# Another order of the first pass's stages on VectorE, ScalarE and TensorE in a gated cross-attention and mixture kernel

**Profile.** The page is one execution under the profiler, slowest core; times in us unless marked ns, Lnnn a source line. Parts: engine busy times, 40 slices in busy tenths (PEclk is TensorE's granted clock), DMA queues, the critical chain, the costliest instruction groups (busy, mean ns, idle before and its releaser), DMA issues.

```text
span 529.2 us, 12821 instructions
## 1 busy us (share of the span) xinstructions
PE 469.7 (89%) x3743; PEld 309.8 (59%) x3743; DVE 329.3 (62%) x1456; ACT 313.8 (59%) x782; POOL 195.9 (37%) x208
## 2 busy tenths in 40 slices
PE   1699999999998989996879999999995789999995
PEld 1355665666665655664427777777772356666663
DVE  4425788888788888887422323232333478888874
ACT  4568777777677677522124433343322789899984
POOL 3500215444445544565600000000008787878300
PEclk9999898988799999996779999999998789999999
DMA  4977233332222222240122434433224446666522
GB/s 111 235 182 183 90 104 112 94 104 81 84 90 85 90 72 80 68 142 31 45 66 60 111 91 118 119 99 83 79 76 109 101 121 157 145 172 164 153 61 79
DMA packets 83563, 56.18 MB, mean 106 GB/s; under 512 B 7811, under 2 KB 74790, under 8 KB 83526
## 3 DMA queue, kind: packets, MB, share of 16 engines
q1 hardware_dynamic: 76070, 47.29, 31.9%
q0 software_dynamic: 7456, 8.43, 7.0%
HBM read 26.07 MB, written 16.91 MB: 81 GB/s over the span
## 4 chain that ended last, share of the span: by engine, by line
PE 38%; DVE 22%; issue 12%; ACT 11%; POOL 10%; DMA 3%; DVEq 1%; ACTq 1%; SPq 0%; POOLq 0%
PE heads L1145 11%; PE bank L1152 10%; ACT s_xn L151 6%; POOL s_xs L739 5%; DVE s_ln_stats L99 3%; POOL s_ex L742 3%; DVE s_cw L1380 3%; PE heads L1031 3%; DVE s_xn L158 2%; POOL slots_x L707 2%; PE bank L1004 2%; DVE s_ln_rstd L135 2%; PE heads L1057 2%; PE bank L1138 1%; DVE s_ln_mv L108 1%
## 5 line engine op out<-in xcount | busy, mean ns | idle before, releaser
L151 ACT ACTIVATE s_xn<-s_xs,s_ln_shift,s_ln_rstd 128x128 f32 (+1 forms) x192 | 77.6, 485 | 37.9 <-DVE s_ln_shift L144 37.5
L880 ACT ACTIVATE s_ht<-heads,s_cols 128x512 f32<-128x512 f32 x64 | 44.0, 687 | 83.6 <-PE heads L1145 83.3
L707 POOL DMA_INDIRECT slots_x<-s_xn,s_sidx x56 | 55.0, 982 | 63.2 <-DVE s_sidx L1468 50.4
L1145 PE MATMUL heads<-s_xet,s_w_sb 128*128 128x512 f32 x128 | 59.4, 608 | 1.7 <-DVE s_xet L1552 1.7
L99 DVE BATCH_NORM_STATS2 s_ln_stats<-s_xs 128x6 f32 (+1 forms) x252 | 54.6, 279 | 3.5 <-issue 1.8
L1152 PE MATMUL bank<-s_w_sb,s_ht 128*128 128x128 f32 x480 | 56.1, 275 | 0.0
L1152 PEld LDWEIGHTS bank<-s_w_sb,s_ht 128*128 128x128 f32 x480 | 54.9, 192 | 0.5 <-issue 0.5
L732 POOL DMA_INDIRECT s_ex<-slots_y,s_gidx x4 | 3.8, 958 | 131.6 <-DMA slots_y<-s_ye 130.7
L739 POOL DMA_INDIRECT s_xs<-slots_y,s_gidx x30 | 46.8, 1558 | 9.1 <-issue 9.1
L694 POOL TENSOR_TENSOR s_hs<-s_hs,s_head_w 128x512 f32<-128x512 f32 x15 | 19.0, 1265 | 69.4 <-DVE s_hs L1418 69.4
L785 ACT ACTIVATE s_ht<-bank 32x512 f32<-32x512 f32 x64 | 37.5, 585 | 3.3 <-PE heads L1042 2.0
(11 more groups left out here) (215 smaller groups left out, 946.3 us busy)
## 6 DMA issues: line engine op xcount, KB each, us to landing
slots_x<-s_xe SPq DMA_DIRECT2D x8, 516.0 KB, 7.3
s_xe<-slots_x SPq DMA_DIRECT2D x16, 258.0 KB, 3.2
s_xs<-in_x_dram SPq DMA_DIRECT2D x16, 256.0 KB, 3.0
s_ctxb<-in_ctx_dram SPq DMA_DIRECT2D x16, 256.0 KB, 3.2
s_kpt<-s_kt SPq DMA_DIRECT2D x16, 256.0 KB, 2.5
s_ks<-s_kt SPq DMA_DIRECT2D x16, 256.0 KB, 2.6
s_w_sb<-in_L_ffn_w_dram SPq DMA_DIRECT2D x16, 256.0 KB, 3.2
slots_y<-s_ye SPq DMA_DIRECT2D x16, 256.0 KB, 2.3
```

What stands on the lines that cost most here:

```text
L151: last = act.activation(out(t), tile(t), ACT.Identity, bias=self.shift[:, j:j + 1], scale=self.rstd[:, j:j + 1])
L707: pool.indirect_dma_start(out=slots_x, out_offset=bass.IndirectOffsetOnAxis(ap=slots_of(g, q)[:, t:t + 1], axis=0), in_=routed(g)[:, q, t, ...
L880: act.activation(ht[:, s_par, c, :], heads[:, c, :], ACT.Gelu_apprx_tanh, bias=col).then_inc(h_done, 1)
L1145: pe.matmul(heads[:, c, :], w1_sb[:, wq, c * P:(c + 1) * P], xet[:, :], start=True, stop=True).then_inc(h_ps, 1)
```

**Timings so far.**

| what | value |
|---|---|
| time, median of 3 runs (lowest to highest) | 527.66 us (527.04 to 530.89) |
| time and span of the profiled execution | 530.95 us, 529.2 us |
| PE / DVE / ACT / POOL busy, share of the span | 89% / 62% / 59% / 37% |
| mean granted TensorE clock | 0.948 of full speed |

**Computes.**

```python
# layer 0: attention with decaying gates, 4 heads of 32
gate_in = concat(q, k, v)                      # q = layernorm(x), k = v = ctx
ig, fg = gate_in @ igate_kernel + igate_bias, gate_in @ fgate_kernel + fgate_bias
log_f = log_sigmoid(fg); cs = cumsum(log_f)    # per head
log_d = where(tri, (cs - cs.T)[1:, 1:] + ig.T, neg)
m = max(log_d, axis=-1); d = exp(log_d - m)
c = q @ (k.T / sqrt(dh)) * d
n = maximum(sum(c), exp(-m))
h = c / (n + eps) @ v
h = h * rsqrt(mean(h**2) + 1e-6) * (1 + rms_scale)
x = x + tanh(g_xattn[0]) * h
# layer 0: mixture, top 1 of 8, capacity 1024 per expert, in order of the tokens
logits = layernorm(x) @ wg; gates = softmax(logits); idx = argmax(gates)
loc = cumsum(one_hot(idx)) - 1                 # place in the expert, dropped beyond the capacity
x = x + tanh(g_ffn[0]) * gate * (gelu(xe @ w1[e] + b1[e]) @ w2[e] + b2[e])
# layer 1: softmax attention with a shared mask, then a dense product
x = x + tanh(g_xattn[1]) * attention(layernorm(x), ctx, ctx, mask, W1, b1, W2, b2)
x = x + tanh(g_ffn[1]) * ((layernorm(x) @ CB.T) * SCB / 127 + bias)
```

**Patch.** Every function and instruction stays; only the order of the calls in the step changes, on ScalarE, TensorE and VectorE. ScalarE takes the RMS guess first, queries and gate rows before the routed exponentials, and squares and softplus before the normalisation of stage zero. TensorE takes head values and turned gates before the token counts, and the decay exponents before the turned rows of stage five. VectorE takes the decayed scores before the choice of stage six and the statistics of stage zero, and normalisers and gate values move up.

```diff
--- before.py
+++ after.py
@@ -836,28 +836,28 @@
 
             def first_pass(at):
                 zero, one, two, three, four, five, six = at
+                if four:
+                    rms_guess(*four)
                 if five:
                     act.wait_ge(ln2.mv_done, five[0] + 1)
                     ln2.act_guess(act, five[0], [(0,)])
-                if four:
-                    rms_guess(*four)
                 if two:
                     values(*two)
+                if one:
+                    queries_by_head(*one)
+                    copy_gate_rows(*one)
                 if six:
                     routed_exp(*six)
                 if zero:
                     act.wait_ge(ln1.mv_done, zero[0] + 1)
                     ln1.act_guess(act, zero[0], [(0,)])
-                if one:
-                    queries_by_head(*one)
-                    copy_gate_rows(*one)
-                if zero:
-                    norm1(*zero)
-                if one:
-                    soft_part(*one)
                 if three:
                     squares(*three)
                     normaliser_squares(*three)
+                if one:
+                    soft_part(*one)
+                if zero:
+                    norm1(*zero)
                 if five:
                     routed_rows(*five)
                 if two:
@@ -1102,20 +1102,19 @@
                     scores(*three)
                 if one:
                     gate_products(*one)
+                if three:
+                    head_values(*three)
+                if one:
+                    turn_gates(*one)
                 if six:
                     while_idle(at, 4)
                     count_tokens(*six)
                 if two:
                     turn_maxima(*two)
-                if three:
-                    head_values(*three)
-                if one:
-                    turn_gates(*one)
+                    decay_exponents(*two)
                 if five:
                     while_idle(at, 3)
                     turn_routed(*five)
-                if two:
-                    decay_exponents(*two)
                 if one:
                     forget_sums(*one)
                 if zero:
@@ -1492,14 +1491,8 @@
 
             def first_pass(at):
                 zero, one, two, three, four, five, six = at
-                if zero:
-                    hold(dve, x_in[zero[2]], zero[1] * 16 + 16, consts)
-                    ln1.dve_stats(dve, 0, xtile(zero[0]))
-                    ln1.dve_moments(dve, zero[0], [(0, zero[0])])
                 if two:
                     running_max(*two)
-                if six:
-                    choose(six[0])
                 if four:
                     for i in range(1, 4):
                         rms_newton(four[0], i)
@@ -1509,11 +1502,21 @@
                 if three:
                     for u in range(2):
                         decayed_scores(three[0], three[2], u)
+                if six:
+                    choose(six[0])
+                if zero:
+                    hold(dve, x_in[zero[2]], zero[1] * 16 + 16, consts)
+                    ln1.dve_stats(dve, 0, xtile(zero[0]))
+                    ln1.dve_moments(dve, zero[0], [(0, zero[0])])
+                if three:
+                    normalisers(*three)
                 if five:
                     ln2.dve_newton(dve, five[0], [(0, five[0])])
                     norm2(*five)
                 if two:
                     token_maxima(*two)
+                if one:
+                    gate_values(*one)
                 if zero:
                     ln1.dve_newton(dve, zero[0], [(0, zero[0])])
                     ln1.dve_shift(dve, zero[0], [(0, zero[0])])
@@ -1521,13 +1524,9 @@
                         clear_and_sum()
                     if isinstance(zero[0], int) and zero[0] == 2:
                         head_weights()
-                if one:
-                    gate_values(*one)
                 if six:
                     gate_weights(*six)
                     find_places(*six)
-                if three:
-                    normalisers(*three)
                 if one:
                     log_forget(*one)
                 if four:
```

**Forecast.** The prediction took a ring through ScalarE (5.1 us) and VectorE (8.7 us) as the bound: 13.8 us against 12.9 to 13.3 a step, some 0.5 us times 14, about 7 us slower; 533 us, between 521 and 544.

**After the run.** Run time went up by 6.9%.

| kernel | time, median of ten (lowest to highest) | ratio to before, 95% interval |
|---|---|---|
| before | 529.04 us (525.85 to 531.25) | |
| changed | 565.41 us (561.5 to 568.3) | 1.0688 (1.065 to 1.0726) |

The account below looks back on a forecast made before the run.

Parts of the forecast that it names:

- the side: Whole kernel: slower by over 1% at 0.43, within 1% at 0.32, faster by over 1% at 0.25.
- the account of what the statistics release: VectorE's step, first pass: statistics and choice, 2.3 us, now stand between Newton steps and the next layer norm shift.
- the softplus wait goes: VectorE, first pass: its softplus wait, 0.85 us a step, should go; worth at most 12 us over some 14 steps.
- GpSimd's addition stalls another instruction instead: VectorE: the scaling leaves GpSimd's addition, the choice's one-hot comparison moves into its place, so the 0.8 us stall stays.
- the ring by the new order alone: First pass, shift to shift: ScalarE's 5.1 us plus VectorE's 8.7 us give 13.8 us a step.
- 12.9 us for a step of the steady part: First pass before the change: time between sets of decay exponentials; the ring was held against 12.9 to 13.3 us.
- the forecast's cost of 7 us: First pass: the longer ring costs some 0.5 us in each of 14 steps, about 7 us.

**Why the prediction had the side right and the size wrong.**

**Main cause.** The change moved the statistics of layer norm 1 from the front of VectorE's step to a place behind the decayed scores and the choice. The engine that issues the DMAs goes through its own list in order: x load, ctx load, then the transfer of the running maxima. The x load waits for the statistics. So the maxima, ready at 150.4 us, left at 158.0 us, 7.6 us later, where before they left 1.4 us after they were ready. TensorE waited up to 3.8 us for them ahead of the decay exponents, and a step in the middle of the pass took 17.1 us instead of 13.8. With the transfer issued ahead of the loads, and nothing else changed, the kernel took 536.7 us instead of 565.4: 28.7 of the 36.4 us. With the statistics put back in front, and the rest of the change left in, it took 530.1 us, the time before. The changed kernel shows the same by itself: once the last x load was issued, at 207.6 us, its steps fell from 17.1 to 13.5 us, though the statistics still came late.

The Trainium skill, "DMA: Bandwidth & Descriptors", section "Anatomy of one DMA — SWDGE (gpsimd) path", says that DMA engines wait on no semaphore: the wait is made on the issuing sequencer before dispatch. The trace of these transfers, issued by SyncE, agrees: the maxima's transfer had all it needed and stood 7.6 us behind another transfer's wait for the statistics.

**The step that failed: the account of what the statistics release.** The prediction counted them, with the choice, as 2.3 us of VectorE's time that enters a ring, and followed the readers of their values only. It did not ask who waits for the statistics to be taken so that a buffer may be filled again. That was the x load, and behind it in the same list stood a transfer that the very same step needs. The trace of before held both: the x load issued 0.3 us after the statistics, and the transfer 2 us after the x load. The forecast's 533 us with an upper end of 544 had no term for this.

**Right: the softplus wait goes, though no gain shows.** VectorE's wait for the softplus was 6.8 us in eight steps and is not among the waits of the changed kernel. The prediction put its worth at 12 us at most. It is gone as well with the statistics back in front, and there the kernel took 530.1 us, no less than before.

**Right: GpSimd's addition stalls another instruction instead.** Before, the four scalings of layer norm 2 took up to 1.95 us when they met GpSimd's addition of the heads to x. Now they take 1.11 us, and the one-hot comparison of the choice, 0.19 us at best, takes 0.89 us in the median: 0.8 us gained, 0.7 us lost.

**Half right: the ring by the new order alone.** The prediction added up a ring through ScalarE and VectorE, from one layer norm shift to the next, of 13.8 us. With the maxima's transfer ahead of the loads the chain that ended last runs through this ring, and it measures 13.8 us. What the prediction held it against was wrong: it took 12.9 us for a step of the steady part, which is the mean from the first to the last step, with the short ones at both ends. In the middle of the pass a step took 13.8 us already before. So the forecast's cost of 7 us, from 0.5 us a step, does not follow from the ring. That this run stayed 7.5 us above before, at 536.7 us, is close to it in part by luck: its middle steps took 14.4 us, and in some of them the scores on TensorE ran at half clock (16 matmuls in 3.39 instead of 1.95 us). The 7.5 us go away with the statistics in front; how they divide between ring and clock was not tried.

**Missed: TensorE's clock.** The prediction took TensorE's durations as they were. From 110 to 230 us the granted clock was 0.96 before and 0.80 after the change. In the middle of the pass the decay exponents follow a wait of 3.4 to 3.8 us and ran at the lower level, 1.2 GHz: 1061 ns each in the median, where the median was 593 ns before. With matmuls without use in that wait, in the loop's eight steps, they ran at 2.4 GHz again and the kernel took 559.5 us instead of 565.4. So behind the late transfer the lower clock adds about 6 us. The Trainium skill, "TensorE: Matmul & The Clock Gate", section "HAM oscillation — how this bites in real kernels", tells of a kernel whose waits for DMA make each following burst start at half clock; the 1061 ns behind these waits agree. The late transfer is not the only thing that goes with half clock, though. In the changed kernel the four exponents at 225.6 us took 3.7 us with no such wait ahead. With the statistics back in front the exponents' median was 978 ns, and the kernel took 530.1 us all the same. So exponents at half clock do not by themselves bring the loss of 36 us; why the clock was low in those other steps stays open.

**The rival that fell.** It could have been TensorE's new order that made the late transfer costly, since the exponents now stand ahead of the turned rows. With them behind again the kernel took 563.6 us, no different from 565.4.

**Another way for the same loss.** With only the statistics moved late in the kernel before, it took 574.2 us, more than the whole change. There the exponents do not wait for the transfer: ScalarE's old list has the guess of layer norm 1, which needs the statistics, ahead of the gate rows, and TensorE's turned gates wait for those. The whole change moves the gate rows ahead of that guess, and its loss comes over the DMA list instead. This reading rests on the chain of that run; ScalarE's order was not varied by itself.

**What to carry to other kernels.**

Before an instruction is moved back in an engine's list, list everything that its semaphore releases, the refills of its buffer included, and for each DMA among them what stands behind it in the same issuing list. A prefetch with a wait of its own belongs behind the transfers that the current step needs; here that order is worth 29 us once the statistics come late. A ring summed from the busy engines alone gives a floor, not a time: ask also which waits on TensorE grow, as the matmuls behind them may run at half clock (1061 instead of 593 ns here). And read the step that a ring is held against from the middle of a pipeline, not as a mean over its ends: 13.8 us here, and not 12.9.

**What the hardware showed beside.**

- A two-operand comparison of 128x32 elements on VectorE, 0.19 us, took up to 1.16 us (L1452), and a scalar-tensor-tensor of the same size up to 1.20 us (L1446), when they began inside GpSimd's addition of 128x512 elements. The decayed scores (128x512), which read one operand from PSUM, kept their 0.68 us while GpSimd multiplied 128x512 elements (L694).
- Four exponents of 128x512 took 1.9 us at a granted clock of 1.0 and 3.6 us behind a wait of 3.5 us. With the statistics back in front they took 3.1 to 3.7 us in ten of 16 groups, in nine of these without a wait for the transfer, and the kernel took 530.1 us, the time before.
